# A fused decoder layer: later weights issued by ScalarE, early q stores ahead of the loads, throwaway turns on TensorE

**Profiler page.** One profiled execution on the slowest core, in us unless ns is written; L12 is line 12 of the kernel. 1 busy time (PEld: TensorE's weight loads), 2 busy tenths in 40 slices (PEclk: granted clock), 3 DMA queues, 4 the chain that ended last, 5 costly groups with the idle time before them and its releaser, 6 DMA issues.

```text
span 1173.0 us, 33327 instructions
## 1 busy us (share of the span) xinstructions
PE 1112.7 (95%) x12645; PEld 878.9 (75%) x12645; DVE 921.3 (79%) x3080; ACT 690.0 (59%) x1574; POOL 357.2 (30%) x591
## 2 busy tenths in 40 slices
PE   3789999999999999999999999879999999999978
PEld 2456767667667767767776765559999999999968
DVE  3868888888888888888888887357888888888767
ACT  2256666666666666666666666635555555555556
POOL 2113334333333333333333423241222212221280
PEclk8679999999999999999999999999999999999989
DMA  7433543544443544454354342351221110100025
GB/s 154 82 95 92 124 120 91 122 118 105 118 118 105 113 120 112 109 123 114 98 122 118 98 114 73 109 153 57 75 61 30 30 29 26 30 30 26 25 84 205
DMA packets 113525, 109.31 MB, mean 93 GB/s; under 512 B 14550, under 2 KB 106198, under 8 KB 110294
## 3 DMA queue, kind: packets, MB, share of 16 engines
q1 hardware_dynamic: 111376, 107.07, 35.1%
q10 hardware_dynamic: 1990, 0.12, 0.1%
HBM read 69.13 MB, written 37.75 MB: 91 GB/s over the span
## 4 chain that ended last, share of the span: by engine, by line
PE 90%; DVE 3%; DMA 2%; issue 2%; ACT 1%; POOL 1%; SPq 0%; ACTq 0%; DVEq 0%; POOLq 0%
PE bank L601 14%; PE bank L805 11%; PE bank L615 10%; PE bank L648 10%; PE bank L660 10%; PE bank L762 7%; PE bank L770 5%; PE bank L715 5%; PE bank L749 5%; PE bank L593 5%; PE bank L629 2%; PE bank L694 2%; PE bank L834 1%; PE bank L844 1%; PE bank L856 1%
## 5 line engine op out<-in xcount | busy, mean ns | idle before, releaser
L1181 DVE TENSOR_REDUCE late<-bank 128x2 f32<-128x512 f32 x512 | 346.6, 684 | 104.4 <-PE bank L660 98.2
L865 ACT ACTIVATE pool<-bank 128x512 f32<-128x512 f32 x512 | 292.8, 600 | 171.5 <-PE bank L648 171.3
L660 PE MATMUL bank<-late,pool 96*128 96x256 bf16 x1024 | 202.2, 280 | 16.6 <-DVE late L1181 8.6
L648 PE MATMUL bank<-pool,late 97*128 97x512 bf16 x512 | 196.2, 385 | 4.7 <-ACT pool L865 1.2
L660 PEld LDWEIGHTS bank<-late,pool 96*128 96x128 bf16 x1024 | 97.1, 100 | 108.0 <-DVE late L1181 20.9
L865 ACT ACTIVATE xres<-bank 128x64 f32<-128x64 f32 x256 | 57.1, 223 | 149.1 <-PE bank L805 147.0
L865 ACT ACTIVATE late<-bank 128x512 f32<-128x512 f32 (+1 forms) x160 | 84.8, 530 | 75.5 <-PE bank L615 52.1
L615 PE MATMUL bank<-pool,late 128*32 128x256 f32 x2048 | 125.9, 387 | 0.5 <-ACT pool L865 0.5
L337 POOL TENSOR_SCALAR ln<-ln 128x2 f32<-128x2 f32 x64 | 14.6, 228 | 343.3 <-DVE ln L1079 343.3
L805 PE MATMUL bank<-uh,Apart 128*128 128x32 f16 x3060 | 116.8, 177 | 2.0 <-DVE uh L1266 1.8
L1266 DVE TENSOR_TENSOR uh<-attn,xres 128x64 f16<-128x64 f32 x255 | 59.0, 231 | 58.7 <-ACT xres L865 58.6
(11 more groups left out here) (130 smaller groups left out, 2255.7 us busy)
## 6 DMA issues: line engine op xcount, KB each, us to landing
pool<-q_parts SPq DMA_DIRECT2D x192, 128.0 KB, 4.0
q_parts<-late SPq DMA_DIRECT2D x96, 128.0 KB
xin<-in_x_dram SPq DMA_DIRECT2D x32, 256.0 KB, 3.2
xres<-in_x_dram SPq DMA_DIRECT2D x32, 256.0 KB, 2.8
cin<-in_ctx_dram SPq DMA_DIRECT2D x32, 256.0 KB, 3.1
x_rows<-xres SPq DMA_DIRECT2D x32, 256.0 KB, 2.1
inp_parts<-inp SPq DMA_DIRECT2D x32, 256.0 KB, 3.3
xin<-x_rows SPq DMA_DIRECT2D x64, 128.0 KB, 2.4
```

What stands on the lines that cost most here:

```text
L648: pe.matmul(sbank[step % 2][:, :], kb[0:MROW + 1, r, kt * P:(kt + 1) * P], qx[0:MROW + 1, r, h:h + 2, :], start=True, stop=True).then_inc( ...
L660: ins = pe.matmul(mbank[step % 2][:, e * S:(e + 1) * S], qx[0:MROW, r, h + e, m * P:(m + 1) * P], kb[0:MROW, r, :], start=True, stop=True)
L865: act.activation(dst, src, func, **kw).then_inc(V(signal), 1)
L1181: dve.tensor_reduce(mx[:, s.ring(MAXES, 2), H * m + h:H * m + h + 2], mbank[step % 2][:, :].rearrange("p (e q) -> p e q", e=2), AX_X, ALU. ...
```

**Starting point.**

| | before |
|---|---|
| time, median of 3 runs | 1174.11 us (1173.67 to 1176.56) |
| the profiled execution | 1174.76 us, span 1173.0 us |
| TensorE (PE) busy | 1112.7 us, 95% of the span |
| VectorE (DVE) busy | 921.3 us, 79% |
| ScalarE (ACT) busy | 690.0 us, 59% |
| GpSimd (POOL) busy | 357.2 us, 30% |
| chain that ended last | PE 90%, DVE 3%, DMA 2% |

**Computes.**

```python
# 1: attention, 16 query heads of 16, one key head and one value head
q = (ln(x) @ wq + bq).reshape(B, S, H, Hd);  k = ln(x) @ wk + bk;  v = ln(x) @ wv + bv
scores = jnp.einsum('bqhd,bkd->bhqk', q, k) / jnp.sqrt(jnp.float32(D))
out = jnp.einsum('bhqk,bkd->bqhd', softmax(scores), v).reshape(B, S, D)
x = x + out @ wo + bo
# 2: a recurrence over the 256 positions, q = ln(x), k = v = context
def step(carry, xs):
    r = decay * r + kt * vt
    inp = (qt * r).reshape(B, D) @ Wi.T + bi
    gate = jax.nn.sigmoid(inp @ Wg.T + bg)
    blended = gate * state + (1.0 - gate) * inp
    state = jnp.tanh(blended @ A.T + inp @ Bm.T)
    out = state @ Wo.T + bo
x = x + scan(step)
# 3: ln(x) quantized to int8 with one scale for all of it, times int8 weights
x = x + (round(ln(x) / x_scale) @ weight_int8.T) * x_scale * weight_scale + bias
```

**Modification.** The loads of the weights that only later stages read move from SyncE, where they stood ahead of slot 1, to ScalarE's queue at the start of the slot in which MAXES works on batch 0. A small copy of ScalarE (`table_set`) stands ahead of its loop. In the QKV stage of batches 0 and 1 the store of the low q part stands ahead of the loads of the high part. TensorE gets `keep_busy(n)`, n transposes of the identity whose result nobody reads: 20 at the start, and others in the first slots.

```diff
--- before.py
+++ after.py
@@ -242,7 +242,7 @@
         dbank = bank[6:8]
 
 
-        names = """qkv_loaded w_ready ident_set wkv_zero const_set setup_t setup_e
+        names = """qkv_loaded w_ready ident_set wkv_zero const_set table_set setup_t setup_e
             ln1_stats ln1_moments ln1_eps ln1_rstd xhat_ready xhatT_ready
             q_biased q_high q_res q_mid q_low high_stored mid_stored low_stored k_steps v_ready
             max_scores max_taken max_row scores_ready probs_ready pv_ready pv_copied sums_inv heads_ready
@@ -420,27 +420,12 @@
             def load(dst, src):
                 sp.dma_start(dst, src).then_inc(V("qkv_loaded"), 16)
 
-            def load_later(dst, src):
-                sp.dma_start(dst, src).then_inc(V("w_ready"), 16)
-
-            def load_weights():
+            def load_first():
 
                 load(wq_sb[:, :, :], wq.rearrange("(k p) n -> p k n", p=P))
                 for k in range(KD):
                     load(bq_c[:, k:k + 1], bq[k * P:(k + 1) * P].rearrange("(p a) -> p a", a=1))
                 load(masks[:, :], row_masks)
-                for (dst, _, _), src in zip(turned, (Wi, Wg, A, Bm, Wo)):
-                    load_later(dst, src.rearrange("(k p) n -> p k n", p=P))
-                for dst, src in ((wo_sb, wo), (w8_raw, w8)):
-                    load_later(dst[:, :, :], src.rearrange("(k p) n -> p k n", p=P))
-                for dst, src in ((bi_c, bi), (bg_c, bg), (bias_c, bias), (ws_c, wscale.rearrange("n a -> (n a)"))):
-                    for k in range(KD):
-                        load_later(dst[:, k:k + 1], src[k * P:(k + 1) * P].rearrange("(p a) -> p a", a=1))
-                for k in range(KD):
-                    load_later(decay_c[:, k:k + 1], decay[0, H // KD * k:H // KD * (k + 1), :]
-                               .rearrange("h (a b) -> h a b", a=1).broadcast_to((H // KD, HD, 1)))
-                for dst, src in ((bo_row, bo), (bo2_row, bo2)):
-                    load_later(dst[:, :], src.rearrange("(a n) -> a n", a=1).broadcast_to((P, D)))
 
             def rows(t, s, stage):
                 return t[bass.ds(s.batch(stage), 1), :, :].rearrange("a (k p) d -> p (a k) d", p=P)
@@ -498,11 +483,16 @@
                     store_q(r, 0, "high_stored")
                     sp.wait_ge(V("q_mid"), s.count(QKV, 1, 1))
                     store_q(r, 1, "mid_stored")
+                    early_low = s.first(QKV) or s.only is not None
+                    if early_low:
+                        sp.wait_ge(V("q_low"), s.count(QKV, 1, 1))
+                        store_q(r, 2, "low_stored")
                     wait_alone(sp, (V("high_stored"), s.count(QKV, 16, 16)),
                                (V("scores_ready"), s.count(QKV, STEPS, -3 * STEPS)))
                     load_q(r, 0)
-                    sp.wait_ge(V("q_low"), s.count(QKV, 1, 1))
-                    store_q(r, 2, "low_stored")
+                    if not early_low:
+                        sp.wait_ge(V("q_low"), s.count(QKV, 1, 1))
+                        store_q(r, 2, "low_stored")
                     sp.wait_ge(V("mid_stored"), s.count(QKV, 16, 16))
                     load_q(r, 1)
                     sp.wait_ge(V("low_stored"), s.count(QKV, 16, 16))
@@ -526,7 +516,7 @@
                     sp.wait_ge(V("x2_biased"), s.count(TAIL, 1, 1))
                     sp.dma_start(time_rows(x2_dram, s, TAIL), xres[:, s.ring(TAIL, 2)]).then_inc(V("x2_stored"), 16)
 
-            slots(sp, body, load_weights, ahead=1)
+            slots(sp, body, load_first, ahead=1)
 
 
             sp.wait_ge(V("x2_stored"), 16 * B)
@@ -572,6 +562,13 @@
         @block.tensor
         def _(pe):
             pe.wait_ge(V("const_set"), 4)
+
+            def keep_busy(n):
+
+                for _ in range(n):
+                    pe.transpose(hbank[:, 0:P], ident[:, :], ident[:, :])
+
+            keep_busy(20)
 
             def turn_weight(n):
                 src, dst, _ = turned[n]
@@ -660,12 +657,18 @@
                             ins = pe.matmul(mbank[step % 2][:, e * S:(e + 1) * S], qx[0:MROW, r, h + e, m * P:(m + 1) * P],
                                             kb[0:MROW, r, :], start=True, stop=True)
                         ins.then_inc(V("max_scores"), 1)
+                        if s.first(MAXES) and step < STEPS - 1:
+                            keep_busy(3)
+                        if setup and step not in (2, 3, 4, 5, 7, 9, 10, 11, 13, 15):
+                            keep_busy(2)
                     if step == 0 and nearly:
                         turn_norm(s)
                     if step == 0 and s.active(QKV):
                         pe.wait_ge(V("xhat_ready"), s.count(QKV, 1, 1))
                         bank_free(pe, T_ORDER, s, 0)
                         turn4(xhat, V("t_xhat"))
+                        if s.first(QKV):
+                            keep_busy(4)
                     if step == 1 and s.active(TAIL):
                         weigh(s, TAIL, 1, 0)
                         if nearly:
@@ -724,6 +729,8 @@
                         for m in range(KD):
                             ins = pe.transpose(tbank[:, m * P:(m + 1) * P], kf[:, 0, m * P:(m + 1) * P], ident[:, :])
                         ins.then_inc(V("t_v"), 1)
+                        if s.only is not None:
+                            keep_busy(48)
                     if step == 9 and s.active(SCORES):
                         weigh(s, SCORES, 0, 2)
                     if step == 13 and s.active(GATE):
@@ -875,6 +882,24 @@
             load(kv_bias[MROW:MROW + HD, :], bv.rearrange("(p a) -> p a", a=1))
             load(kv_bias[0:MROW, :], bk.rearrange("(a p b) -> a p b", a=1, b=1).broadcast_to((6, HD, 1)))
             act.wait_ge(V("const_set"), 4)
+            copy(scol[:, :], power[:, :], "table_set")
+
+            def load_later(dst, src):
+                act.dma_start(dst, src).then_inc(V("w_ready"), 16)
+
+            def load_weights():
+                for (dst, _, _), src in zip(turned, (Wi, Wg, A, Bm, Wo)):
+                    load_later(dst, src.rearrange("(k p) n -> p k n", p=P))
+                for dst, src in ((wo_sb, wo), (w8_raw, w8)):
+                    load_later(dst[:, :, :], src.rearrange("(k p) n -> p k n", p=P))
+                for dst, src in ((bi_c, bi), (bg_c, bg), (bias_c, bias), (ws_c, wscale.rearrange("n a -> (n a)"))):
+                    for k in range(KD):
+                        load_later(dst[:, k:k + 1], src[k * P:(k + 1) * P].rearrange("(p a) -> p a", a=1))
+                for k in range(KD):
+                    load_later(decay_c[:, k:k + 1], decay[0, H // KD * k:H // KD * (k + 1), :]
+                               .rearrange("h (a b) -> h a b", a=1).broadcast_to((H // KD, HD, 1)))
+                for dst, src in ((bo_row, bo), (bo2_row, bo2)):
+                    load_later(dst[:, :], src.rearrange("(a n) -> a n", a=1).broadcast_to((P, D)))
 
             def turned_weight(n):
                 if n == 0:
@@ -893,6 +918,8 @@
             def body(s):
                 last, nearly = s.batch(GATE) == B - 1, s.batch(GATE) == B - 2
                 setup = s.only is None and s.batch(MAXES) == 1
+                if s.only is None and s.first(MAXES):
+                    load_weights()
                 for step in range(STEPS):
                     if setup and step in range(4, 16, 2):
                         turned_weight((step - 4) // 2)
```

**Predicted.** Steady state was taken as bound by TensorE and untouched, the change acting in the first 80 us: 3.5 + 1.8 + 2.0 - 0.5 = 6.8 us less, about 1167.3 us, range 1162 to 1172.

**Effect.** About level: a run takes 0.26% more time than it did.

The changed kernel took 1178.14 us, the median of 20 runs (1175.2 to 1183.06), beside 1175.01 us for the kernel before (20 runs, 1171.86 to 1177.86). The ratio is 1.0026, with a 95% interval of 1.0016 to 1.0036: 0.26% slower, or about 3 us. The profiled execution of the changed kernel took 1178.85 us, span 1177.0 us.

What follows compares the result with a forecast made beforehand.

Steps and rivals of the forecast that it cites:

- The price of the collision: At the pipeline's start: later weights leave ScalarE at about 19 us while q parts are reloaded; 1.5 to 2 us off.
- The start: Chain to the first maxima: they start near 24.5 us, 3.5 us sooner.
- The first term: Ahead of the first q store: early table load and first q product at a warmed clock, about 2.8 us less.
- The other two: Before the first maxima: low store ahead of the high part's loads gains some 2.4 us; later weights cost 1.5 to 2.
- The clock: Slots beginning near 40 and 60 us: throwaway turns make them start at full clock, 1.8 and about 2 us less.
- the first of the two terms: Slot beginning near 40 us: starts at the full clock thanks to throwaway turns, 1.8 us less.
- The second: Slot beginning near 60 us: starts at the full clock thanks to throwaway turns, about 2 us less.
- The cost of the turns: Throwaway turns between the maxima: little cost, as VectorE paces the maxima; 0.5 us taken off.
- The other side: First maxima: 48 half-clock turns delay them some 5 us, turns stretch steps, weights delay q loads; 1177 us; slower 0.04.
- The delayed q loads: Part of the way to a slower kernel: the weights delay the q loads, helping it end at 1177 us; slower 0.04.

**Why the prediction was wrong.**

The prediction was 1167.3 us (1162 to 1172) and faster by over 0.3% with a chance of 0.84; the kernel took 1178.14 us, and 1175.01 us before it, which is 0.26% slower. The forecast was added up from first row maxima 3.5 us sooner, two later slots at the full clock for 1.8 and 2 us, and 0.5 us off for the throwaway turns. The row maxima of a batch can only begin when SyncE has stored the three parts of its q to DRAM and loaded them again. "First", "second" and "third" maxima are those of batches 0, 1 and 2.

**The main cause.** ScalarE issues 1.8 MB of later weights from 18.8 us on, just as SyncE stores and reloads the q parts of batch 1. The low store of that batch took 12.05 us and its reload 8.36 us, and TensorE waited 6.56 us for them ahead of the second row maxima, which began at 41.36 us where they had begun at 39.84. With the weights back on SyncE ahead of the second slot, and all the rest of the change kept, the kernel took 1171.55 us, ratio 0.9975 (0.996 to 0.999). With the weights alone moved it took 1179.63 us, ratio 1.0039 (1.0021 to 1.0057). With about half of their bytes taken out and every issue kept, the wait was 3.31 us and the time 1174.94 us.

That two engines issue the loads does not give them two sets of DMA engines: the share of the 16 went to 1.03, 1.17 and 1.06 in the windows from 20 to 36 us. The Trainium skill says the same in "DMA: Bandwidth & Descriptors", section "Issuing engines are not separate DMA queues": DMAs started by different engines interleave on the same 16, and only the issue time is saved. The trace agrees: beside ScalarE's weights a store of SyncE took 12.05 us, where one took 4.13 us in the kernel before.

**The price of the collision: the step that failed.** The prediction saw that weights and q parts would meet, and put 1.5 to 2 us on it, for the reloads of batch 0 and the first maxima alone. Batch 0 was hardly touched: its reloads took 8.5 us from the first issue to the last landing, and 8.4 us when the weights were held back until later. The victim was batch 1, whose three stores went out from 18.71 us, together with the weights, and were never followed to the second maxima. From its first store to its last reload there were 22.6 us, where there were 13.7 us with the weights held back. The first maxima take some 11 us, and the transfers of batch 1 have to be done by their end. They took until 41.3 us. So 3.5 us gained at the first maxima were a loss of 1.5 us at the second: a gain of one stage counts only as far as the next stage's input is there.

**The start: the right number, in part by luck.** It was forecast that the first maxima start near 24.5 us, 3.5 us sooner: 2.8 us by the early table load and the q product at the full clock, 2.4 us by the low store ahead of the loads, less 1.5 to 2 us for the weights. They started 3.55 us sooner on TensorE (24.02 in place of 27.57 us) and 3.76 us sooner on VectorE (24.45 in place of 28.21). The first term holds: the first q store was issued 3.24 us sooner (11.82 in place of 15.06 us). The other two were both much too large, and cancelled. From the first q store to the first maxima there were 12.20 us, and 12.51 us before the change, so the new order of the stores, the weights included, was worth 0.3 us.

**The clock: the second step that failed.** It was forecast that the slots near 40 and 60 us begin at the full clock, worth 1.8 and 2 us. The turns did keep the clock at 1.00 through the first maxima, but with 0.64 us of work for TensorE between 36 and 42 us it had fallen to 0.50 by the second, and the four turns of `xhat` took 0.85 us as before. Where the wait was gone, with the weights on SyncE, the q product that follows the second maxima's start took 1.99 us, where the changed kernel's took 3.07, and the way from the second to the third maxima was 18.82 us with the turns and 20.00 us without them. So the first of the two terms was real, at 1.2 us rather than 1.8, but hung on the data being there. The second was not: at 57.63 us that kernel's maxima matmuls took 0.61 us for two, the time they have at half the clock, in spite of the turns, and 0.39 us in the same kernel without turns. Without any turn the changed kernel took 1178.84 us, so there they were worth nothing.

**The cost of the turns: allowed for, but in the wrong place.** Half a microsecond was allowed for them. They did not lengthen the first maxima, which VectorE paces: sixteen steps end at 34.8 us from a start of 24.02, about 10.8 us. In the slot of the second maxima, at half the clock, two pairs of them stood on the chain of waits, 0.43 us each, so 0.86 us. The way from the second to the third maxima was 21.20 us, where it had been 20.09; without any turn it was 21.16 us, so on balance they neither cost nor gave anything there.

**The other side.** The strongest way to a slower kernel was seen as 1177 us, near the 1178.14 measured, but by 48 throwaway turns that hold the first maxima back at half the clock and others that stretch their steps. In this kernel they did not, with nothing to spare: the 48 ended at 24.01 us, as the data landed. With the weights held back they did, by 1.4 us, since the q product ahead of them ran late. The delayed q loads that the prediction also named there are the real cause, those of the second batch.

**What stays open.** ScalarE makes one copy to `mneg` in each slot, and from the fourth copy on all the kernels go at the same pace. In the profiles the changed kernel is 2.6 us behind at the third maxima and 4.7 us behind at the fourth copy. Nearly all of the difference comes from one slot, between the third and the fourth copy, which took 23.87 us where it had taken 22.02, and which has a granted clock of 0.59 and 0.55 from 104 to 112 us, where the kernel before has 0.85 and 1.00. Such stretches move about from kernel to kernel: without the turns the same slot ran at 1.00 throughout and took 20.61 us, and with the weights on SyncE it took 20.68 us but the slot ahead of it 23.29, where the kernel before has 21.35. So in a single trace some 3 us hang on them. What brings them was not settled, and no part of the change was shown to. The median difference, 3.1 us, is nearer to the 2.6 us; that the collision makes up just these 3.1 us is not shown, that it is what turned the change from faster to slower is.

**What to carry to other kernels.**

Loads moved out of the way of one transfer land beside another: before moving them, follow every batch whose data moves in the new window, not the first alone, to the stage that reads it, and look at the DMA share there, not at which engine issues. A start brought forward is worth what the next input allows; here 3.5 us at the first stage ended in a wait of 6.56 us at the second. And holding loads back on a compute engine costs that engine's issue time: when ScalarE waited with the weights until the reloads of batch 1 had landed, at 33.5 us, its nineteen loads took it 9.8 us, its next copy came 5.6 us too late for TensorE, and the kernel took 1178.11 us.

**What was not expected of the hardware.**

- Single issues got slow while the DMA engines were full. ScalarE's first `bo_row` load took 4.72 us to issue at 30.32 us, at DMA shares of 1.17 and 1.06, and 4.95 us in the same kernel without turns; with the weights held back it took 0.47 us. SyncE's q loads in the same microseconds took 0.30 to 0.42 us each to issue, so it did not hit every issue; which ones it hits is not shown.
- A full share can move few bytes: 133 GB/s at a share of 1.06 from 32 to 36 us, where the q parts, the last weight loads and one load of x were under way, and 248 GB/s at 1.17 from 26 to 32 us.
- A full clock in a slot that VectorE paces is worth something all the same: from the first to the second maxima 11.07 us with turns and 12.28 us without, with the weights out of the way in both.
